# Where the second half's scatters stand: beside the block results, or all ahead of them

## The chip, the cores and the metric

The kernel runs on one core of a Trainium2 chip. The metric is the device time of one execution in microseconds (us), the median of several runs. The engines are named as in the profile: PE is TensorE (matmuls), PEld its weight loads, DVE is VectorE, ACT is ScalarE, POOL is GpSimd, SP is SyncE, which issues most DMAs. All engines run their own list of instructions in order, and wait for each other through semaphores.

## What is computed

The reference is a decoder of two layers over 64 sequences of 128 tokens with 128 features, each layer with self attention, cross attention and a feed-forward part, a layer norm behind each. The change lies in the first layer's feed-forward part, a mixture of eight experts, of which each token takes its best two, and one shared expert that all tokens take:

```
gate_out = x @ gate_w
top_v, top_i = top_k(gate_out, 2)
w = softmax over the two chosen, 0 elsewhere
out = sum over e of swiglu(x, ew1[e], ew2[e], ew3[e]) * w[:, e]
out = out + swiglu(x, sw1, sw2, sw3)
x = layernorm(x + out)
```

where `swiglu(x, w1, w2, w3)` is `(h * sigmoid(h) * (x @ w2)) @ w3` with `h = x @ w1`.

## The kernel before

The whole network is one program of stages; `experts_sparse` is the one that matters here. It computes only the two chosen experts of each token, by sorting the tokens into blocks of 128 slots that all belong to one expert.

First, DVE works out from the logits where each token goes: `idx[0]` is the slot of a token's best expert, `idx[1]` that of its second best, for each of the 64 sequences (`nseq`). The sequences are in two halves of 32 (`hseq`), and each half has its own 72 blocks (`few`), so `nblocks` is 144 and the blocks of a half need the scatters of that half alone.

Then three kinds of work follow, each engine having its own list:

- **Scatters** (L2178, POOL). `scatter(h, n)` writes the 128 rows of one sequence of half `h` into `slots` in device memory by an indirect DMA. A half has 64 of them, 32 for the best experts and 32 for the second best. Between the two sets the token's label and weight in `routed_x` are changed (L2174, L2176), for which POOL waits until the first 32 have landed. Each counts up the semaphore `scattered[h]`.
- **The shared expert** (`shared`, on PE, ACT, DVE; SP stores its result, L1876). It takes 32 steps, one for each pair of sequences. In a step PE makes `h` and `hu` (L1911, four matmuls each), ACT takes the tanh of `h` (L1991), DVE makes the gated product (L2108, L2113), PE multiplies by the third weight (L1919), and DVE adds the rest (L2118). PE works two steps ahead; ACT waits for PE through the semaphore `h_ps`. It needs no slot and no scatter.
- **The blocks** (`step`, on PE, ACT, DVE, SP and POOL). For each of the 144 blocks SP loads 128 slots into `xb`, one of eight buffers (L1881), PE turns them (L1976) and makes `h` and `hu` with the block's expert (L1949, L1952), ACT takes the tanh (L1999), DVE makes the product (L2127, L2132), PE turns it (L1961), ACT copies it (L2003), PE multiplies by the third weight (L1969), ACT scales it by the token's weight into `ob`, one of four buffers (L2007), and POOL writes the rows to their tokens' places in `results` by an indirect DMA (L2187). PE, ACT and DVE come to the blocks when their lists are through with the shared expert. The first 16 and the last few blocks are written out, the others run in a loop of eight.

POOL's list sets where the scatters stand. Before, the 64 of the first half come first, then for each of the first 64 blocks one scatter of the second half and the block's result, then the results of the other 80 blocks. POOL waits for `ob_sb` before each result. SP waits for all of `scattered[0]` before its first block load, behind all of the shared expert's stores, and for all of `scattered[1]` before block 72.

Of the kernel before, what the change touches and what calls it, by code (L numbers as in the profile page):

```python
# [1772 lines left out]
def experts_sparse(K, D, tag, routed, nseq):  # L1773
# [16 lines left out]
    with ExitStack() as ctx:  # L1790
# [75 lines left out]
        with nc.Block(no_gpsimd_drain=True) as block:  # L1866
            @block.sync
            def _(sp):
                sp.dma_start(route[:], D["c_route"]).then_inc(consts_in, 16)
                sp.dma_start(token[:], D["c_token"]).then_inc(consts_in, 16)  # L1870
                for t, name in enumerate(("t_gate", "t_up", "t_down")):
                    sp.dma_start(tern[t], D[name]).then_inc(late_in, 16)
                sp.dma_start(causal, D["c_causal"]).then_inc(late_in, 16)
                def store(u):
                    need(sp, added, u.done())
                    sp.dma_start(shared_rows[u.n][:, :, 2, :], of_pair(acc[:], u)).then_inc(shared_out, 16)  # L1876
                pipeline(sp, store, ring, pairs, 0, ring, pairs, pairs)

                def step(b):
                    need(sp, kept[b.slot], (b - deep).landed())  # L1880
                    sp.dma_start(xb[b.slot][:], slot_blocks[b.n]).then_inc(xb_in[b.slot], 16)  # L1881
                sp.wait_ge(scattered[0], 16 * nseq)
                pipeline(sp, step, deep, nblocks, 0, deep, few, few)
                sp.wait_ge(scattered[1], 16 * nseq)
                pipeline(sp, step, deep, nblocks, few, few, nblocks, nblocks)
                sp.wait_ge(shared_out, 16 * pairs)
                for i in range(deep):
                    sp.wait_ge(kept[i], 16 * len(range(i, nblocks, deep)))
# [274 lines left out]
            @block.gpsimd  # L2163
            def _(pool):
                K.clear(pool)
                pool.wait_ge(placed, 4)
                pool.wait_ge(K.emptied, 16 * (nblocks // BLANKS))

                def scatter(h, n):
                    k, s = n // hseq, h * hseq + n % hseq  # L2170
                    if n == hseq:
                        there = slice(h * hseq, (h + 1) * hseq)
                        pool.wait_ge(scattered[h], 16 * hseq)
                        pool.tensor_scalar(x[:, there, P:P + 1].bitcast(U32), token[:, there].rearrange("p (s a) -> p s a", a=1),  # L2174
                                           1, None, ALU.add).then_inc(relabelled, 1)
                        pool.tensor_copy(x[:, there, P + 1:P + 2], p2[:, there, :]).then_inc(relabelled, 1)  # L2176
                        pool.wait_ge(relabelled, 2 * h + 2)
                    pool.indirect_dma_start(slots, bass.IndirectOffsetOnAxis(idx[k][:, s:s + 1], 0), x[:, s, :],  # L2178
                                            None).then_inc(scattered[h], 16)

                for n in range(nseq):
                    scatter(0, n)
                for b in range(nblocks):
                    if b < nseq:
                        scatter(1, b)
                    pool.wait_ge(ob_sb, b + 1)
                    pool.indirect_dma_start(results, bass.IndirectOffsetOnAxis(xb[b % deep][:, P:P + 1].bitcast(U32), 0),  # L2187
                                            ob[b % ring][:], None).then_inc(kept[b % deep], 16)
                for i in range(deep):
                    pool.wait_ge(kept[i], 16 * len(range(i, nblocks, deep)))  # L2190
                pool.dma_reset()
# [78 lines left out]
```

## Time and profile before

| | |
|---|---|
| median of 3 runs | 2801.65 us (2795.28 to 2804.2) |
| profiled execution, its own time | 2807.06 us |
| its span, first to last instruction | 2805.3 us |
| PE busy | 2554.0 us (91%) |
| DVE, ACT, POOL busy | 1849.7, 1728.6, 1396.3 us |
| POOL, scatters L2178 | 128, 123.2 us busy |
| POOL, block results L2187 | 144, 138.4 us busy, 233.6 us idle before them |
| from the first scatter to the last block result | 1149.82 to 1684.91 us |

A row of the timeline gives start, length, engine, line, operation and what it writes from what it reads; neighbours of one kind are merged (x4 is four of them). In brackets stands how long the engine was idle before it and what ended that: an instruction whose end had just moved the semaphore, "issue" where the profile shows nothing that the engine waited for, and "remote" where the semaphore moved and no instruction of this core had just ended. A stretch is given in us from the span's start. PEclk is the granted share of TensorE's full clock.

### The profile page before, as it was taken

The numbers are of one execution on the slowest core, as the hardware profiler recorded it, in microseconds if no ns is written. First come the engines' busy times: TensorE is split into PE (matmuls) and PEld (weight loads), VectorE is DVE, ScalarE is ACT, GpSimd is POOL, SyncE is SP. The second block draws the span as 40 slices with busy tenths as digits, with TensorE's granted clock in tenths as the row PEclk, the third lists the DMA queues.
The fourth block names the chain that finished last, engine by engine and source line by source line (L and its number), as shares of the span: only waits on it lengthen the run. The fifth ranks groups of instructions, "written<-read, shape, count | busy, mean of one in ns | idle before, by whom it ended". The sixth has DMA issues, their size and how long they took to land. (4 is left out here: it accounts for less than half of the span.)

```text
span 2805.3 us, 96096 instructions
## 1 busy us (share of the span) xinstructions
PE 2554.0 (91%) x29930; PEld 2038.5 (73%) x30057; DVE 1849.7 (66%) x5434; ACT 1728.6 (62%) x6375; POOL 1396.3 (50%) x2914
## 2 busy tenths in 40 slices
PE   7999999999999999448777989999999899999995
PEld 6888887677777776337555776888888688888884
DVE  3556554688888886325223445888888578888886
ACT  4666664455555554002334664888888688888873
POOL 2333332343433433440655445777777456666664
PEclk9999999999999999669978999999999999999997
DMA  5323232111111111112222221111111111111100
GB/s 154 102 81 89 78 108 62 36 51 45 50 47 47 50 45 30 56 48 55 64 60 62 66 62 49 52 50 50 50 50 48 34 30 33 31 29 32 30 27 11
DMA packets 270163, 151.39 MB, mean 54 GB/s; under 512 B 51777, under 2 KB 263745, under 8 KB 270017
## 3 DMA queue, kind: packets, MB, share of 16 engines
q1 hardware_dynamic: 261312, 131.57, 17.4%
q0 software_dynamic: 8704, 17.97, 1.8%
q8 instruction: 79, 1.29, 0.2%
q14 instruction: 68, 0.55, 0.1%
HBM read 92.52 MB, written 48.51 MB: 50 GB/s over the span
## 5 line engine op out<-in xcount | busy, mean ns | idle before, releaser
L1196 ACT ACTIVATE pr<-psS,small 128x128 f32<-128x128 f32 x1024 | 365.8, 383 | 94.4 <-DVE small L1267 91.9
L1638 DVE TENSOR_REDUCE small<-psS 128x2 f32<-128x496 f32 x512 | 321.2, 669 | 88.2 <-PE psS L1497 87.0
L1590 ACT ACTIVATE pr<-psT 120x512 f32<-120x512 f32 (+1 forms) x384 | 215.0, 595 | 138.8 <-PE psT L1493 123.9
L1481 PE MATMUL psT<-cross_Qm,cross_xf 32*120 32x512 f32 (+1 forms) x768 | 292.1, 641 | 0.5 <-ACT pr L1590 0.2
L2187 POOL DMA_INDIRECT results<-experts_ob,experts_xb x144 | 138.4, 961 | 233.6 <-ACT experts_ob L2007 217.9
L1196 ACT ACTIVATION_READ_ACCUMULATOR pr<-psS,small 128x1 f32 x1024 | 225.9, 221 | 0.0
L2127 DVE SCALAR_TENSOR_TENSOR experts_bgh<-experts_bth,psS 128x256 f32<-128x256 f32 x144 | 60.6, 421 | 232.3 <-ACT experts_bth L1999 146.9
L1486 PE MATMUL psS<-cross_xf,cross_Qm 32*128 32x248 f32 x1024 | 204.9, 423 | 1.1 <-DVE small L1638 0.8
L1267 DVE TENSOR_REDUCE small<-psS 128x8 f32<-128x1024 f32 x128 | 156.7, 1224 | 61.6 <-PE psS L1160 61.6
L963 POOL TENSOR_SCALAR pr<-pr,small 128x120 f32<-128x120 f32 x512 | 178.8, 366 | 19.3 <-DVE small L917 19.3
L821 ACT ACTIVATE pr<-psS,small 128x120 f32<-128x120 f32 x512 | 178.6, 389 | 5.0 <-DVE small L936 5.0
L1497 PE MATMUL psS<-cross_xf,cross_Qm 32*128 32x248 f32 x1024 | 177.9, 372 | 0.0
L489 ACT ACTIVATE pr<-pr,small 128x48 f32<-128x48 f32 x512 | 166.8, 331 | 3.7 <-DVE small L556 3.7
L1119 PE MATMUL psT<-ident,pr 128*128 128x128 f32 x1024 | 162.0, 281 | 0.2
L1160 PEld LDWEIGHTS psS<-self_qk,self_Qm 32*128 32x128 f32 x2048 | 125.8, 188 | 46.1 <-issue 46.1
L2178 POOL DMA_INDIRECT slots<-routed_x,experts_idx x128 | 123.2, 962 | 65.8 <-issue 38.4
L1160 PE MATMUL psS<-self_qk,self_Qm 32*128 32x128 f32 x2048 | 150.4, 286 | 0.0
L475 ACT COPY self_Y<-psW 128x512 f32<-128x512 f32 x128 | 68.7, 589 | 127.0 <-PE psW L460 127.0
L1481 PE MATMUL psS<-cross_Qm,cross_xf 32*120 32x512 f32 (+1 forms) x256 | 144.0, 642 | 0.0
L1512 PEld LDWEIGHTS psW<-pr,cross_Vx 120*32 120x32 f32 (+1 forms) x4096 | 104.1, 110 | 52.8 <-issue 51.9
L1512 PE MATMUL psW<-pr,cross_Vx 120*32 120x128 f32 (+1 forms) x4096 | 138.3, 276 | 0.6 <-ACT pr L1590 0.6
L1590 ACT ACTIVATE pr<-psS 120x512 f32<-120x512 f32 (+1 forms) x128 | 76.1, 595 | 99.0 <-PE psT L1493 99.0
(330 smaller groups left out, 7996.9 us busy)
## 6 DMA issues: line engine op xcount, KB each, us to landing
self_parts<-results SPq DMA_DIRECT2D x64, 192.0 KB, 2.4
slots<-blank SPq DMA_DIRECT2D x18, 520.0 KB
experts_xb<-slots SPq DMA_DIRECT2D x144, 65.0 KB
self_near<-in_x SPq DMA_DIRECT2D x128, 64.0 KB, 1.8
between<-self_xo SPq DMA_DIRECT2D x128, 64.0 KB, 1.6
cross_x<-between SPq DMA_DIRECT2D x128, 64.0 KB, 1.8
cross_res<-between SPq DMA_DIRECT2D x128, 64.0 KB, 1.8
self_x<-in_x SPq DMA_DIRECT2D x64, 64.0 KB, 1.8
```

The lines of the kernel that those rows point to most:

```text
L489: last = act.activation(head(pr[e.slot], h), head(pr[e.slot], h), ACT.Exp, bias=nmax[e.slot % 2][:, h:h + 1], accum_out=tot[e.slot][:, h:h ...
L821: last = act.activation(pr[b.slot][:, i * P:i * P + CTX], S0[:, i * P:i * P + CTX], ACT.Exp, bias=nmax[b.slot % 2][:, i:i + 1], accum_out= ...
L963: last = pool.tensor_scalar(pr[w.slot][:, i * P:i * P + CTX], pr[w.slot][:, i * P:i * P + CTX], inv[w.slot][:, i:i + 1], 1.0, ALU.mult, AL ...
L1119: last = pe.transpose(W[half][:, n * P:(n + 1) * P], pr[t.slot % 4][:, (4 * half + n) * P:(4 * half + n + 1) * P], K.ident[:])
L1160: last = pe.matmul(K.S[u.slot % 2][:, 512 * half + m * P:512 * half + (m + 1) * P], Qm[i.slot % 2][rows(g), m * P:(m + 1) * P], qk[i.slot] ...
L1196: last = act.activation(pr[e.slot % 4][:, cols], K.S[e.slot % 2][:, cols], ACT.Exp, bias=nmax[e.slot % 4][:, n:n + 1], accum_out=tot[k.slo ...
L1481: pe.matmul(to[0:size, :], xf[t.slot][rows(g), every][:, places[ck]], Qm[t.slot][rows(g), :], start=True, stop=False)
L1486: pe.matmul(to[:, 0:CTX + P], Qm[c.slot][rows(g), P * j0:P * j0 + P], xf[c.slot][rows(g), every], start=True, stop=True)
L1497: pe.matmul(to[:, 256:256 + CTX + P], Qm[c.slot][rows(g), P * j0 + P:P * j0 + 2 * P], xf[c.slot][rows(g), every], start=True, stop=True).t ...
L1512: last = pe.matmul(W1[rows(g), cols], Vx[t.slot][0:size, ck, g, 32 * j:32 * j + 32], PT[2 * ck + g // 2][0:size, 512 * (g % 2) + P * j:512 ...
L1590: act.activation(PT[k][0:sizes[ck], 512 * n:512 * n + 512], T[turn[2 * r + n]][0:sizes[ck], :], ACT.Exp).then_inc(exped, 1)
L1638: dve.tensor_reduce(nmax[c.slot % 2][:, J * sg[n] + j0:J * sg[n] + j0 + 2], src, AX.X, ALU.max, negate=True).then_inc(maxed, 1)
```

## The change

Both halves' scatters are issued in one loop ahead of the block results. Nothing else is changed: the scatters, the results and the waits are the same, and so are the lists of PE, DVE, ACT and SP. Lines behind the edit have numbers lower by one, so that the block results' L2187 is L2186 in the changed kernel.

```diff
-                for n in range(nseq):
-                    scatter(0, n)
+                for h in range(2):
+                    for n in range(nseq):
+                        scatter(h, n)
                 for b in range(nblocks):
-                    if b < nseq:
-                        scatter(1, b)
                     pool.wait_ge(ob_sb, b + 1)
                     pool.indirect_dma_start(results, bass.IndirectOffsetOnAxis(xb[b % deep][:, P:P + 1].bitcast(U32), 0),
                                             ob[b % ring][:], None).then_inc(kept[b % deep], 16)
```

How POOL's list begins in this stage, before (`slots<-` rows are scatters, `results<-` rows block results):

```order
L2163 UNCONDITIONAL_BRANCH
L128 ISA x54
L2178 DMA slots<-routed_x,experts_idx 18432x130 x32
L2174 TENSOR_SCALAR routed_x<-experts_token 128x32
L2176 COPY routed_x<-experts_p 128x32
L2178 DMA slots<-routed_x,experts_idx 18432x130 x33
L2187 DMA results<-experts_ob,experts_xb 25600x128
```

And now:

```order
L2163 UNCONDITIONAL_BRANCH
L128 ISA x54
L2178 DMA slots<-routed_x,experts_idx 18432x130 x32
L2174 TENSOR_SCALAR routed_x<-experts_token 128x32
L2176 COPY routed_x<-experts_p 128x32
L2178 DMA slots<-routed_x,experts_idx 18432x130 x64
```

The 33rd scatter of the first block's place was the first of the second half; now 31 more of them follow it at once.

The middle of the second half's scatters on POOL, before, where the label is changed between two block results:

```order
L2178 DMA slots<-routed_x,experts_idx 18432x130
L2187 DMA results<-experts_ob,experts_xb 25600x128
L2174 TENSOR_SCALAR routed_x<-experts_token 128x32
L2176 COPY routed_x<-experts_p 128x32
L2178 DMA slots<-routed_x,experts_idx 18432x130
L2187 DMA results<-experts_ob,experts_xb 25600x128
```

And now, to the end of the stage:

```order
L2174 TENSOR_SCALAR routed_x<-experts_token 128x32
L2176 COPY routed_x<-experts_p 128x32
L2178 DMA slots<-routed_x,experts_idx 18432x130 x32
L2186 DMA results<-experts_ob,experts_xb 25600x128 x144
L1866 UNCONDITIONAL_BRANCH
```

The relabelling and the last 32 scatters have moved ahead of the first block result, and the 144 results stand in one row.

## Rows read from the trace of the kernel before

**Rows 1.** Stretches: length; busy us of PE, PEld, DVE, ACT, POOL; clock, DMA share, GB/s.

```profile
1149.82:1158.41 8.59, 5.27 (x22) 4.54 (x23) 6.78 (x11) 0.60 (x1) 6.76 (x7) 0.80 0.14 47
1158.41:1234.05 75.64, 15.08 (x64) 11.61 (x62) 4.29 (x8) 1.79 (x3) 56.57 (x61) 0.57 0.17 57
...
1242.85:1311.10 68.25, 67.76 (x400) 62.05 (x400) 43.91 (x79) 14.33 (x24) 0.00 (x0) 0.96 0.17 49
1322.84:1524.22 201.38, 146.36 (x699) 111.56 (x698) 53.05 (x126) 77.40 (x253) 121.17 (x128) 0.85 0.24 62
1524.22:1684.91 160.69, 144.39 (x867) 115.71 (x866) 68.86 (x173) 99.32 (x313) 76.86 (x80) 1.00 0.21 64
```

**Rows 2.** Timeline of POOL in the experts' stage.

```profile
1149.82 1.43 POOL L2178 DMA_INDIRECT slots<-routed_x,experts_idx  x1 [27.11 <-DVE routed_x L2093]
...
1191.79 0.35 POOL L2174 TENSOR_SCALAR routed_x<-experts_token 128x32 uint32<-128x32 uint32 x1 [1.41 <-DMA slots<-routed_x,experts_idx]
...
1233.09 0.96 POOL L2178 DMA_INDIRECT slots<-routed_x,experts_idx  x1 [0.30 <-issue]
1322.84 0.96 POOL L2187 DMA_INDIRECT results<-experts_ob,experts_xb  x1 [88.79 <-ACT experts_ob L2007]
...
1332.37 0.96 POOL L2187 DMA_INDIRECT results<-experts_ob,experts_xb  x1 [2.27 <-ACT experts_ob L2007]
...
1522.96 0.96 POOL L2178 DMA_INDIRECT slots<-routed_x,experts_idx  x1 [0.30 <-issue]
...
1527.04 0.96 POOL L2187 DMA_INDIRECT results<-experts_ob,experts_xb  x1 [1.86 <-ACT experts_ob L2007]
```

**Rows 3.** Busy time by stretches of ACT's L1991 alone (x: steps started).

```profile
1158.41:1234.05 75.64, 1.79 (x3) 0.57 0.17 57
...
1242.85:1311.10 68.25, 14.33 (x24) 0.96 0.17 49
...
1158.41:1166.90 8.49, 0.60 (x1) 1.00 0.25 78
...
1191.50:1234.05 42.55, 0.60 (x1) 0.50 0.16 54
```

**Rows 4.** Timeline of ACT in the shared expert.

```profile
1168.53 0.60 ACT L1991 ACTIVATE experts_th<-psS 128x512 f32<-128x512 f32 x1 [9.51 <-remote]
1201.47 0.60 ACT L1991 ACTIVATE experts_th<-psS 128x512 f32<-128x512 f32 x1 [32.35 <-remote]
1241.38 1.08 ACT L1991 ACTIVATE experts_th<-psS 128x512 f32<-128x512 f32 x2 [39.31 <-remote]
...
1306.87 0.60 ACT L1991 ACTIVATE experts_th<-psS 128x512 f32<-128x512 f32 x1 [2.02 <-PE psS L1911]
```

**Rows 5.** Timeline of PE in the shared expert: the matmuls of `h`.

```profile
1162.52 1.03 PE L1911 MATMUL psS<-routed_xT,e 128*128 x4
...
1170.11 2.07 PE L1911 MATMUL psS<-routed_xT,e 128*128 x4 [3.07 <-DVE experts_gh L2108]
```

**Rows 6.** Timeline of DVE in the shared expert.

```profile
1234.45 0.69 DVE L2113 TENSOR_TENSOR experts_gu<-experts_gh,psS 128x512 f32<-128x512 f32 x1 [31.66 <-remote]
...
1243.67 0.68 DVE L2108 SCALAR_TENSOR_TENSOR experts_gh<-experts_th,psS 128x512 f32<-128x512 f32 x1
```

**Rows 7.** Timeline of PE in the first blocks.

```profile
1326.77 0.69 PE L1949 MATMUL psS<-e,experts_xbT 128*128 x2 [0.26 <-issue]
```

**Rows 8.** Timeline of ACT in the first blocks.

```profile
1329.97 0.38 ACT L1999 ACTIVATE experts_bth<-psS 128x256 f32<-128x256 f32 x1 [1.17 <-PE psS L1949]
1331.45 0.37 ACT L2003 COPY experts_bguT<-psS 128x256 f32<-128x256 f32 x1 [1.10 <-remote]
```

**Rows 9.** Timeline of POOL at the last block results: one of them.

```profile
1680.08 0.96 POOL L2187 DMA_INDIRECT results<-experts_ob,experts_xb  x1 [1.20 <-ACT experts_ob L2007]
```

## The prediction

> **What bounds the kernel now.** The page's list of groups is read first, because the change touches one engine's list only. GpSimd (POOL) issues 128 scatters (L2178) and 144 result writes (L2187), each 0.96 us of its time and 0.30 to the next in a row (the page's list, in the table above; [rows 2]). A table by stretches comes second [rows 1]; its cuts are POOL's own times [rows 2]. The reader is to see four stretches. From 1149.82 to 1234.05 POOL issues the 64 scatters of the first half back to back, one per 1.26 us, and TensorE (PE) is nearly idle: 15 us busy out of the 75.6 from 1158.41 on, at a granted clock of 0.57 of the full. From 1242.85 to 1311.10 POOL does nothing and PE is busy 67.8 of 68.3 us: that is the shared expert. From 1322.84 to 1524.22 the first 63 intervals between block results pass with one scatter in each: 201.4 us, 3.20 us a block. From 1524.22 to 1684.91 the other 80 pass without a scatter: 160.7 us, 2.01 us a block, PE busy 90%.
>
> Why is PE idle in the first stretch? The program lets the shared expert run beside the scatters; only the blocks need the slots. Yet of its 32 steps (one L1991 on ScalarE, ACT, per pair of sequences) only three start between 1158.41 and 1234.05, while 24 start in the 68 us after 1242.85 [rows 3]. ACT's rows show what they wait for: the step at 1168.53 had waited 9.5 us, the one at 1201.47 32.4, the one at 1241.38 39.3, released by "remote" [rows 4]. That word stands where the semaphore moved and no instruction had just ended. The matmuls that these steps read are older by far: the one at 1201.47 reads the four of 1162.52, which ended at 1163.55, and the one at 1241.38 those of 1170.11, ended at 1172.18 [rows 5]. So the work was done, and the word that it was done came 38 and 69 us later, while POOL issued without a pause. After 1242 the steps follow each other every 2.62 us, 2.02 of waiting for the matmuls and 0.60 of work (1306.87) [rows 4]. VectorE (DVE) shows the same once, a start at 1234.45 after 31.7 us of "remote", right after POOL's last scatter [rows 6].
>
> In the first block stretch the pattern repeats on a small scale. From 1322.84 POOL issues back to back until 1330.10, and then waits 2.27 us for the next result [rows 2]. The matmuls of 1326.77 end at 1327.46 [rows 7], but L1999 on ACT, which reads what they made, starts only at 1329.97 (its row names L1949 because the next block's matmuls had just ended), and the copy behind it waits 1.1 us more for "remote" [rows 8]; that wait ends when POOL has stopped. So I read this as one fact: **back-to-back indirect DMAs hold up the signals of finished matmuls**, and gaps on POOL let them through.
>
> **The change part by part.** It adds no instruction and takes none away; 64 scatters and one relabelling (L2174, L2176) move from between the block results to the front of them, on POOL's list alone. SP's list is as before: the shared stores, then the block loads, of which the second half waits for the second half's scatters, which are now long landed.
>
> The second batch is a copy of the first: 84.2 us from 1149.82 to the end of the scatter of 1233.09, with the relabelling's pause inside, 1.41 us of it for the landing [rows 2]. Its first DMA follows in 0.3 us rather than coming cold (1.43 against 0.96 us), so 84.0, from 1234.05 to about **1318.1**.
>
> What does the shared expert do meanwhile? If the signals ran freely it would end at 1311.1 as before. By my reading they don't: in the first batch three steps started in 75.6 us, and two in the 67.2 us after 1166.9 (the starts of 1168.53 and 1201.47), which scaled to 84.0 us are 3.3 and 2.5. I take **3 steps**, worth 3 x 2.62 = 7.9 us. The lag of 7.3 us between the last scatter and ACT's release (1234.05 to 1241.38) follows the second batch as it followed the first. So the shared expert ends 84.0 - 7.9 = **76.1 us later**, at about 1387, and the first result, which is 11.7 us behind it (1311.1 to 1322.84, SP's first loads among that), comes at about 1399. Bounds: no step at all, +84.0; twice as many, +68.3.
>
> The blocks then run without scatters. The first 16 are written out ahead of the loop, as the last few are behind it; the last are 2.2 us apart, 1.20 of waiting and 0.96 of issue (1680.08) [rows 9]. I take 16 x 2.2 = 35.2 and 47 at the second stretch's 2.01 = 94.5, together 129.7 where 201.4 stood: **-71.7 us**. Bounds: all 63 at 2.01, -74.8; all at 2.2, -62.8, which I hold for unlikely, since the 80 measured intervals contain those last ones. That POOL's gaps do not close there: 0.96 us of issue in a 2.01 us block, and PE's granted clock reads 1.00 in that stretch against 0.85 in the mixed one [rows 1]; the full 2.4 GHz is thus inside the 2.01 that I use.
>
> What had hidden the 64 moved scatters so far? Nothing: they cost 1.19 us a block on the path. What would hide them now is the shared expert, and that is the cover that fails. Sum: +76.1 - 71.7 = **+4.4 us**. The profiled execution took 2807.06 us (span 2805.3), so 2811.5; it lies 5.4 us over the median of the runs, 2801.65, and on that the sum gives **2806**. The next late thing is PE itself in the blocks, as now.
>
> One rule of the Trainium skill speaks against this reading. A row of DVE right behind the scatters has the length of a later one, 0.69 us at 1234.45 against 0.68 at 1243.67 [rows 6], so no operation is slowed; only its start is. The page "SBUF — State Buffer", section "Who interferes with whom", holds that only the port pair shared by VectorE and GpSimd causes contention, and says "PE and ACT never wait on anyone." By that rule nothing on POOL could hold back a shared step that reads PSUM, and the kernel would come out as in the first rival. ACT's waits of 32 and 39 us in [rows 4] do not fit it.
>
> **The rivals.** *The scatters are covered.* The stall belongs to something that happens once in the first batch (the loops of ACT and DVE are entered there, at about 1164), and the second batch runs beside a shared expert that goes on at 2.62 us a step. The batch ends at 1318.1, before the first result of 1322.84, and the whole 71.7 us is won: 2730. For it: seven scatters ran up to 1158.41 [rows 1] with everything on time. Against it: the blocks' stretch, long after any loop entry, shows the same late starts, and its pace changes exactly at the last scatter (1522.96), not elsewhere.
>
> *The signals come through thinner delays.* At the start of the stall ACT still got one step in 8.5 us (1158.41 to 1166.90) [rows 3]; at that rate 10 steps pass in 84 us, the shared expert ends 84.0 - 26 = 58 us later, and the sum is -14: 2788. Against it: the waits grew in the first batch, 9.5, 32.4, 39.3.
>
> *Nothing comes through (slower).* Place: the shared expert between 1234 and 1318. The second batch starts with a backlog already waiting and no pause but one; if it ends with the same step pending, the delay is the full 84.0 and the sum +12.3: 2814. It is slower by over 8.4 us from the point at which fewer than 1.5 steps pass (84.0 - 2.62 n - 71.7 = 8.4). For it: the last 42.5 us of the first batch let one step through [rows 3].
>
> *The blocks stay slow.* The 3.20 us a block come from something else in the first 64 blocks than the scatters; then only the 76 us remain: 2878. Against it: the second half's slots begin with block 72, and the pace changes nine results earlier, with the last scatter (1522.96; the first result with no scatter ahead of it starts at 1527.04) [rows 2].
>
> **How the numbers follow.** I give my forecast 0.60, the covered scatters 0.07, the thinner delays 0.11, nothing through 0.20, slow blocks 0.02. A measurement of this kernel can tell about 0.3%, 8.4 us, from no change. The forecast's own range is -6 (six steps and 2.01 throughout: 68.3 - 74.8) to +13 (three steps and 2.2: 76.1 - 62.8), most of it within the 8.4; I count 0.02 of its 0.60 as faster, 0.07 as slower. Faster: 0.07 + 0.10 of the thinner delays + 0.02 = 0.19. Slower: 0.17 of "nothing through", 0.07 and 0.02 = 0.26. Same: 0.55. The range leaves out the covered scatters, the slow blocks, half of the thinner delays and some 0.05 of the tails: from 2801.65 - 15 to 2801.65 + 16, so 2787 to 2818.
>
> **What the profile after would show.** Right: POOL's scatters in one run from about 1150 to 1318 with two short pauses; PE idle and at half its clock for most of that time, ACT's "remote" waits adding up to roughly twice the present 81 us; about 11 or 12 shared steps started by 1326, the last near 1383; the first result near 1399, then 2.0 us a block throughout, the last near 1689. Wrong, and by how much: shared steps 2.6 us apart between 1234 and 1318 (the first rival), or results over 3 us apart with no scatter left (the last). If the shared expert ends at about 1370 or at 1395, only the number of steps in the second batch was misjudged.

## The result and the profile after

The changed kernel takes **2816.97 us** (median of 6 runs, 2811.41 to 2818.26), the kernel before 2802.31 beside it (6 runs, 2795.28 to 2804.85): a ratio of 1.0049, 95% interval 1.0039 to 1.0059. That is 14.7 us slower. The time lies in the range given (2787 to 2818), 1.0 us from its upper end; but the likeliest case, no change within 0.3%, did not come true, since the whole interval lies above 1.003. The profiled execution took 2818.26 us (span 2816.5), against 2807.06 (2805.3) before. The two traces thus show 11.2 of the 14.7 us; the profiled execution of before lies 4.8 us over its kernel's median and the one after 1.3 over its own, which is the rest.

The table by stretches of the changed kernel (length; busy us of PE, PEld, DVE, ACT, POOL; clock, DMA share, GB/s) is cut at POOL's own times: first batch of scatters, second batch, from its end to ACT's release, the rest of the shared expert, the first 63 intervals between block results, the other 80. It answers to [rows 1].

```profile
1148.47:1231.66 83.19, 25.83 (x102) 20.28 (x100) 12.79 (x21) 2.98 (x5) 62.57 (x66) 0.65 0.18 57
1231.66:1314.66 83.00, 11.70 (x32) 8.59 (x32) 3.42 (x6) 1.20 (x2) 62.08 (x66) 0.50 0.17 55
1314.66:1328.55 13.89, 0.00 (x0) 0.00 (x0) 0.14 (x1) 0.00 (x0) 0.00 (x1) 0.50 0.01 5
1328.55:1390.50 61.95, 60.93 (x361) 55.90 (x362) 40.38 (x72) 13.62 (x23) 0.00 (x0) 0.96 0.17 49
1402.42:1534.97 132.55, 116.96 (x697) 93.18 (x695) 53.05 (x126) 80.09 (x253) 60.49 (x63) 1.00 0.22 63
1534.97:1695.77 160.80, 145.45 (x869) 117.27 (x868) 68.88 (x173) 99.77 (x313) 77.08 (x80) 0.99 0.22 63
```

The second row is the change: PE is busy 11.7 of 83.0 us, at a granted clock of 0.50 (the 1.2 GHz level), and ACT gets two operations done. The fifth is what it buys: 63 blocks in 132.6 us instead of 201.4, PE at its full 2.4 GHz. The third is the surprise. Nothing runs on PE, ACT or POOL for 13.9 us after the last scatter has ended.

ACT's timeline in the shared expert (start, us, engine, line, operation; in brackets the idle time before it and what ended it) answers to [rows 4].

```profile
1183.99 0.60 ACT L1991 ACTIVATE experts_th<-psS 128x512 f32<-128x512 f32 x1 [20.59 <-remote]
1218.41 0.60 ACT L1991 ACTIVATE experts_th<-psS 128x512 f32<-128x512 f32 x1 [33.82 <-remote]
1263.27 0.60 ACT L1991 ACTIVATE experts_th<-psS 128x512 f32<-128x512 f32 x1 [44.26 <-issue]
1308.19 0.60 ACT L1991 ACTIVATE experts_th<-psS 128x512 f32<-128x512 f32 x1 [44.33 <-remote]
1328.55 1.09 ACT L1991 ACTIVATE experts_th<-psS 128x512 f32<-128x512 f32 x2 [19.76 <-remote]
...
1386.87 0.60 ACT L1991 ACTIVATE experts_th<-psS 128x512 f32<-128x512 f32 x1 [2.02 <-PE psS L1911]
```

Every shared step in the second batch waits 44 us, and regularly so: 1263.27 to 1308.19 is 44.9 us. What they wait for is far older, as in [rows 5]. PE's timeline, the matmuls of `h` behind two of those steps:

```profile
1219.88 2.07 PE L1911 MATMUL psS<-routed_xT,e 128*128 x4 [8.31 <-issue]
...
1264.74 2.07 PE L1911 MATMUL psS<-routed_xT,e 128*128 x4 [8.08 <-issue]
```

PE works two steps ahead: it may write a step's `h` once the step two before it has been read from the same buffer. So the four of 1219.88, which follow ACT's step of 1218.41 and ended at 1221.95, belong to the step two further on, that of 1308.19, which reads them 86 us later; and those of 1264.74, ended at 1266.81, are read at 1328.55. The profile models the end of a matmul, but PE's list runs in order, and its next matmuls behind those of 1219.88 started long before 1308.19:

```profile
1252.88 2.07 PE L1911 MATMUL psS<-routed_xT,e 128*128 x4 [30.93 <-issue]
```

DVE's timeline, which answers to [rows 6], shows the same wait for PE, and a prompt start where it waits for ACT:

```profile
1252.14 0.69 DVE L2113 TENSOR_TENSOR experts_gu<-experts_gh,psS 128x512 f32<-128x512 f32 x1 [32.41 <-remote]
...
1296.97 0.69 DVE L2113 TENSOR_TENSOR experts_gu<-experts_gh,psS 128x512 f32<-128x512 f32 x1 [32.38 <-remote]
...
1308.94 0.69 DVE L2108 SCALAR_TENSOR_TENSOR experts_gh<-experts_th,psS 128x512 f32<-128x512 f32 x1 [10.95 <-ACT experts_th L1991]
...
1328.41 0.69 DVE L2113 TENSOR_TENSOR experts_gu<-experts_gh,psS 128x512 f32<-128x512 f32 x1 [18.79 <-remote]
```

The late starts of both engines taken together, 1252.14, 1263.27, 1296.97, 1308.19, lie 11.1, 33.7 and 11.2 us apart, one or three times 11.2: a grid with four places to a step. A step has three signals of PE (`h_ps`, `hu_ps`, `out_ps`); what the fourth place is, these rows don't say. L2108 of 1308.94, in contrast, starts 0.15 us behind the end of ACT's operation.

POOL's timeline, which answers to [rows 2] and [rows 9]: the last scatter, the first block result, the one that closes the first 63 intervals, and the last.

```profile
1313.70 0.96 POOL L2178 DMA_INDIRECT slots<-routed_x,experts_idx  x1 [0.30 <-issue]
1402.41 0.96 POOL L2186 DMA_INDIRECT results<-experts_ob,experts_xb  x1 [87.75 <-ACT experts_ob L2007]
...
1534.97 0.96 POOL L2186 DMA_INDIRECT results<-experts_ob,experts_xb  x1 [1.52 <-ACT experts_ob L2007]
...
1695.77 1.29 POOL L2186 DMA_INDIRECT results<-experts_ob,experts_xb  x1 [0.30 <-issue]
```

The trace's own sum: the scatters start 1.35 us earlier; the first result comes 253.9 us behind the first scatter instead of 173.0, **+80.9**; the first 63 intervals take **-68.8**; the other 80 take +0.1. Together +10.9, and the last result starts at 1695.77 instead of 1684.91.

### The profile page after: what moved, and what is told of

The parts are those of the page before. It is cut to its first block and busy times, and to the rows that moved or that the text cites. A ratio compares the mean times of both kernels' runs of the same rounds, so it can differ in the third digit from the quotient of the medians.

```text
span 2816.5 us, 96096 instructions
## 1 busy us (share of the span) xinstructions
PE 2528.5 (90%) x29930; PEld 2021.0 (72%) x30057; DVE 1850.7 (66%) x5434; ACT 1734.1 (62%) x6375; POOL 1401.3 (50%) x2914
## 3 DMA queue, kind: packets, MB, share of 16 engines
q0 software_dynamic: 8704, 17.97, 1.8%
## 5 line engine op out<-in xcount | busy, mean ns | idle before, releaser
L2186 POOL DMA_INDIRECT results<-experts_ob,experts_xb x144 | 138.9, 964 | 243.5 <-ACT experts_ob L2007 239.9
L1911 PE MATMUL psS<-routed_xT,e 128*128 (+1 forms) x256 | 74.2, 437 | 145.0 <-issue 86.5
L1911 PEld LDWEIGHTS psS<-routed_xT,e 128*128 128x128 f32 x256 | 52.7, 219 | 157.1 <-issue 96.8
L1991 ACT ACTIVATE experts_th<-psS 128x512 f32<-128x512 f32 x32 | 18.9, 596 | 230.1 <-remote 118.5
L475 ACT COPY self_Y<-psW 128x512 f32<-128x512 f32 x128 | 68.8, 589 | 126.8 <-PE psW L460 126.8
```

## Experiments

Theory: indirect DMAs issued back to back on POOL hold up PE's signals; a gap between them lets the signals through. Rivals: something else that goes with the scatters does it, namely SP's shared stores or other DMA traffic, POOL's being busy, or any DMA issue by POOL. The first four kernels were run once each beside a run of the kernel before of 2798.54 us. Lines that the edits add shift the line numbers by one or a few in some kernels.

### SP's shared stores held back until all scatters have landed

```diff
                 def store(u):
...
+                for h in range(2):
+                    sp.wait_ge(scattered[h], 16 * nseq)
                 pipeline(sp, store, ring, pairs, 0, ring, pairs, pairs)
```

> The changed kernel, with SP's stores of the shared expert held back until all 128 scatters have landed. In both traces the late signals begin with SP's first store (1158.62 us before, 1157.13 after), so the stores beside the scatters are a suspect. Theory (POOL's indirect DMAs alone hold up PE's signals): the shared expert still crawls, 9 to 12 steps started when the scatters end, time 2817 plus up to 20 for the stores that now come late, so 2815 to 2840. Rival (it takes SP's DMA beside POOL's): the shared expert runs at 2.6 us a step from 1153, all 32 steps have started by 1240, the first result comes at about 1345, time 2745 to 2765.

Measured: 2806.9 us. ACT's timeline in the second batch, with no store of the shared expert issued yet:

```profile
1250.33 0.60 ACT L1993 ACTIVATE experts_th<-psS 128x512 f32<-128x512 f32 x1 [44.19 <-remote]
1295.23 0.60 ACT L1993 ACTIVATE experts_th<-psS 128x512 f32<-128x512 f32 x1 [44.31 <-remote]
```

The crawl is the same to a tenth of a microsecond, 44.9 us a step, so the stores have no part in it. The time itself is below the 2815 to 2840 expected. Of the 11.4 us between this span and that of the changed kernel, 5.5 lie ahead of the first scatter (1143.01 instead of 1148.47); the first result comes 253.2 us behind the first scatter, as in the changed kernel (253.9).

### Arithmetic in place of the second half's scatters

```diff
+                    if h == 1:
+                        need(pool, spaced, n)
+                        pool.tensor_tensor(K.pr[3][:, 512:1024], K.wide[:, 0, :], K.wide[:, 1, :], ALU.add).then_inc(spaced, 1)
+                        return
                     pool.indirect_dma_start(slots, bass.IndirectOffsetOnAxis(idx[k][:, s:s + 1], 0), x[:, s, :],
                                             None).then_inc(scattered[h], 16)
...
```

`need(pool, spaced, n)` waits until the `n` operations before have ended. SP's two DMAs, the waits that go with them and the line that makes the semaphore `spaced` are left out of the cut, here and in the other kernels that use it. As this kernel and the next leave out the sorting of the second half, their outputs are not the network's; the blocks are as many and as large.

> The changed kernel, where POOL issues no scatter for the second half but 64 tensor_tensor of 128x512 in their place, one by one; the second half's rows are written in token order by two large DMAs of SP, ahead of the shared expert's stores, so its blocks are not sorted by expert. Theory (it takes the indirect DMAs): from POOL's last scatter on the shared expert runs at 2.6 us a step while POOL computes, ends at about 1312, the blocks at 2.06 us each, time 2730 to 2755. Rival (a busy POOL, through the ports that it shares): steps 30 us and more apart while POOL computes, time 2800 to 2820.

Measured: 2733.73 us. POOL computes without a pause for some 87 us, from 1233.09, and the shared expert runs beside it (POOL, then ACT):

```profile
1233.09 7.98 POOL L2186 TENSOR_TENSOR pr<-wide 128x512 f32<-128x512 f32 x6
```

```profile
1239.86 1.11 ACT L1997 ACTIVATE experts_th<-psS 128x512 f32<-128x512 f32 x2 [21.89 <-remote]
...
1250.81 0.60 ACT L1997 ACTIVATE experts_th<-psS 128x512 f32<-128x512 f32 x1 [2.02 <-PE psS L1917]
```

After the first batch's own delay (released at 1239.86) each step waits about 2.0 us for its matmuls, as undisturbed. A busy POOL holds nothing up.

### Plain DMAs in place of the second half's scatters

```diff
+                    if h == 1:
+                        pool.dma_start(slot_blocks[few + n], x[:, s, :]).then_inc(scattered[h], 16)
+                        return
                     pool.indirect_dma_start(slots, bass.IndirectOffsetOnAxis(idx[k][:, s:s + 1], 0), x[:, s, :],
                                             None).then_inc(scattered[h], 16)
```

> The changed kernel with the second half's 64 scatters as plain DMAs from POOL, one sequence's rows to one block in token order (the second half is not sorted by expert). The bytes, the queue and their number are the same, without the list of rows. Theory (whatever POOL issues as a DMA back to back holds the signals up): as the changed kernel, steps 30 to 45 us apart in the second batch, 2805 to 2820. Rival (it is the indirect form): the shared expert runs at 2.6 us a step in the second batch, blocks from about 1323, 2730 to 2755.

Measured: 2731.15 us. The same 64 transfers of 65 KB, from the same queue and at more than twice the rate (32 in 17.09 us, 0.53 us each):

```profile
1230.79 17.09 POOL L2179 DMA_DIRECT2D slots<-routed_x  x32
```

```profile
1237.54 1.11 ACT L1991 ACTIVATE experts_th<-psS 128x512 f32<-128x512 f32 x2 [30.27 <-remote]
1243.81 0.60 ACT L1991 ACTIVATE experts_th<-psS 128x512 f32<-128x512 f32 x1 [5.16 <-PE psS L1911]
...
1254.29 0.60 ACT L1991 ACTIVATE experts_th<-psS 128x512 f32<-128x512 f32 x1 [2.01 <-PE psS L1911]
```

The plain DMAs run until 1268.56, with a pause for the relabelling. The release, 6.7 us behind the last indirect DMA, and the steps fall into their time, and nothing is late. The page shows the same 8704 packets and 17.97 MB in POOL's queue for both kernels. So the theory as I wrote it for this run (any DMA that POOL issues back to back) fell and its rival came true: it is neither POOL's DMA issue as such nor the number of bytes and packets; it is the indirect form. What in that form does it, the list of rows, the scattered places or POOL's longer work on each, this run does not say.

### A gap behind each of the second half's scatters

```diff
                     pool.indirect_dma_start(slots, bass.IndirectOffsetOnAxis(idx[k][:, s:s + 1], 0), x[:, s, :],
                                             None).then_inc(scattered[h], 16)
+                    if h == 1:
+                        need(pool, spaced, n)
+                        pool.tensor_tensor(K.pr[3][:, 512:1024], K.wide[:, 0, :], K.wide[:, 1, :], ALU.add).then_inc(spaced, 1)
```

> The changed kernel, with a tensor_tensor of 128x512 on POOL (about 1.04 us, in SBUF alone) behind each of the second half's 64 scatters, so that no two of these follow each other within 0.3 us. Theory (gaps between indirect DMAs let PE's signals through): the scatters come one per 2.4 to 2.6 us until about 1390, the shared expert goes on at about 2.6 us a step from 1240 and is through by 1320; results then wait for POOL until 1390 and follow at 2.0 us, so 2800 to 2810. Rival (POOL being busy, with whatever, or the scatters at any pace hold the signals up): steps 30 to 45 us apart until 1390, then the rest, time 2870 to 2895.

Measured: 2801.25 us, with a longer batch (to 1388.6), but a free shared expert. POOL's and ACT's timelines:

```profile
1269.07 0.98 POOL L2179 DMA_INDIRECT slots<-routed_x,experts_idx  x1 [0.17 <-issue]
1270.09 1.28 POOL L2183 TENSOR_TENSOR pr<-wide 128x512 f32<-128x512 f32 x1
1271.54 0.98 POOL L2179 DMA_INDIRECT slots<-routed_x,experts_idx  x1 [0.17 <-issue]
```

```profile
1247.19 0.60 ACT L1992 ACTIVATE experts_th<-psS 128x512 f32<-128x512 f32 x1 [34.47 <-remote]
...
1252.46 0.60 ACT L1992 ACTIVATE experts_th<-psS 128x512 f32<-128x512 f32 x1 [1.96 <-PE psS L1912]
1255.08 0.60 ACT L1992 ACTIVATE experts_th<-psS 128x512 f32<-128x512 f32 x1 [2.02 <-PE psS L1912]
```

One indirect DMA per 2.47 us, and steps 2.62 us apart from about 1250 on.

### How long the gap must be: a filler of 128 and of 16 columns

The same edit with a smaller operation, run once each, beside a run of the kernel before of 2798.70 us.

```diff
-                        pool.tensor_tensor(K.pr[3][:, 512:1024], K.wide[:, 0, :], K.wide[:, 1, :], ALU.add).then_inc(spaced, 1)
+                        pool.tensor_tensor(K.pr[3][:, 512:640], K.wide[:, 0, 0:128], K.wide[:, 1, 0:128], ALU.add).then_inc(spaced, 1)
```

> As the spaced kernel, with a tensor_tensor of 128x128 (about 0.45 us) behind each of the second half's scatters in place of 128x512, so that they come one per about 1.8 us. Theory: if the signals come through in any gap of POOL's DMAs, the shared expert runs at 2.6 us a step from 1245 here too; the batch ends at about 1350, the first result at about 1351, 2760 to 2770. If the gap has to be longer, the steps stretch to 5 to 45 us and the first result comes behind 1390: 2800 to 2830.

> As the last, with a tensor_tensor of 128x16, so that the scatters come one per about 1.5 us. Theory: a gap that is shorter than one signal's needs lets some through: steps of 3 to 20 us in the batch, which ends at about 1330; 2750 if it is as free as with the long filler, 2780 to 2815 if not. Rival (the length of the gap does not matter, only that something stands between the scatters): free, about 2745.

Measured: 2761.8 and 2792.41 us. First the kernel with 128 columns, whose spaced scatters begin at 1235.14, POOL and ACT:

```profile
1269.12 0.98 POOL L2179 DMA_INDIRECT slots<-routed_x,experts_idx  x1 [0.17 <-issue]
1270.13 0.46 POOL L2183 TENSOR_TENSOR pr<-wide 128x128 f32<-128x128 f32 x1
1270.76 0.98 POOL L2179 DMA_INDIRECT slots<-routed_x,experts_idx  x1 [0.17 <-issue]
```

```profile
1255.35 0.60 ACT L1992 ACTIVATE experts_th<-psS 128x512 f32<-128x512 f32 x1 [44.19 <-remote]
1270.99 0.60 ACT L1992 ACTIVATE experts_th<-psS 128x512 f32<-128x512 f32 x1 [15.04 <-remote]
...
1281.29 0.60 ACT L1992 ACTIVATE experts_th<-psS 128x512 f32<-128x512 f32 x1 [2.11 <-PE psS L1912]
1283.90 0.60 ACT L1992 ACTIVATE experts_th<-psS 128x512 f32<-128x512 f32 x1 [2.01 <-PE psS L1912]
```

Then ACT with the filler of 16 columns, where POOL issues one indirect DMA per 1.41 us:

```profile
1277.65 0.60 ACT L1992 ACTIVATE experts_th<-psS 128x512 f32<-128x512 f32 x1 [5.10 <-remote]
1284.71 0.60 ACT L1992 ACTIVATE experts_th<-psS 128x512 f32<-128x512 f32 x1 [6.46 <-remote]
```

| time from one indirect DMA to the next | a shared step every |
|---|---|
| 1.26 us (changed kernel) | 44.9 us |
| 1.41 us (16 columns) | 1.7 to 10.7 us, about 5 (13 starts from 1264 to 1330) |
| 1.64 us (128 columns), from about 1275 on | 2.6 us |
| 2.47 us (512 columns) | 2.62 us |

The effect falls off steeply. With 0.15 us more between the scatters most of the delay is gone, with 0.38 us all of it, but only once what was late has come in: with 128 columns one step still waits 44.19 us, and the last long wait ends 36 us after the spacing began (1270.99); with 512 columns it ends after 13 us (1234.67 to 1247.19). The kernel with 128 columns issues as many scatters ahead of the blocks as the changed kernel and 64 operations more, and yet takes 37 us less than the kernel before: the order of the change can win; without gaps the cover fails.

### Half of the moved scatters

```diff
-                for h in range(2):
-                    for n in range(nseq):
-                        scatter(h, n)
+                for n in range(nseq):
+                    scatter(0, n)
+                for n in range(hseq):
+                    scatter(1, n)
                 for b in range(nblocks):
+                    if b < hseq:
+                        scatter(1, hseq + b)
```

> One half of the change alone: 32 of the second half's 64 scatters ahead of the block results, the other 32 beside the first 32 blocks. Theory: the batch is 40.4 us longer, of which one or two steps of the shared expert (2.6 to 5.2 us) come back, the lag behind the last scatter is 7 to 14 us as in the two traces, and 32 blocks lose 1.1 us each, 35 us: 0 to +9 against before, 2800 to 2811, about half of the change's +13.8. Rival (the loss of the change comes from the second relabelling or from the block stage and not from the batch): the whole +14 or nothing.

Measured: 2802.52 us (10 runs, 2797.8 to 2805.49) beside 2796.02 (13 runs), ratio 1.0016 [1.0004, 1.0029]. That is +6.5 us, about half of the change's +14.7. POOL's row of the last scatter ahead of the first block result, and ACT's release:

```profile
1275.21 1.07 POOL L2178 DMA_INDIRECT slots<-routed_x,experts_idx  x1 [0.28 <-POOL routed_x L2176]
```

```profile
1285.57 1.09 ACT L1991 ACTIVATE experts_th<-psS 128x512 f32<-128x512 f32 x2 [40.82 <-remote]
```

The scatter of 1275.21 is the 97th (the one that stands beside the first block, behind the relabelling); it ends at 1276.28, 9.3 us ahead of the release, and the 96th at 1273.03, 12.5 us ahead of it. Counted the same way, from the end of the last scatter ahead of the first result, the lag was 6.8 and 6.7 us behind 64 scatters (arithmetic, plain DMAs), 7.3 behind 65 (before), and 13.3 and 13.9 behind 128 (late stores, the changed kernel). It grows with the batch, but I have no run that says what sets it.

### The kernel before, with its scatters paced by the shared expert

If spacing is what matters, the first half's scatters should be spread over the shared expert instead of being issued ahead of it. Here each of them, in the kernel before, waits until a number of shared steps are done: one scatter per step, three per two steps, or two per step.

```diff
                 for n in range(nseq):
+                    need(pool, added, min(n, pairs))
                     scatter(0, n)
```

The other two have `min(2 * n // 3, pairs)` and `min(n // 2, pairs)` there. (Steps come in pairs of sequences, so `pairs` is 32.)

> The kernel before, with one wait more on POOL: scatter n of the first half waits until n pairs of the shared expert are finished (32 at most), so one scatter per step of 2.62 us, the other 32 back to back behind them. The second half's scatters stand beside the block results as before. Theory (indirect DMAs that follow each other within 0.3 us hold up PE's signals, spaced ones do not): the shared expert runs at 2.6 us a step from 1153 and ends at about 1240, the last scatter of the first half at about 1284, the first result at about 1296 instead of 1322.8; -27 us, 2765 to 2785. Rival (each scatter costs its 1.2 us wherever it stands, as in the comparison of before and after): 2795 to 2815.

> As the last, with three scatters of the first half per two steps of the shared expert, 48 beside it and 16 behind. Theory: if half a step's pause in every 5.2 us is enough for the signals, the first result comes at about 1274, -49 us, 2745 to 2765; if pairs of scatters already hold a signal for a step, the steps stretch and it is nearer to the last kernel, 2765 to 2790. Rival (1.2 us each wherever they stand): 2795 to 2815.

> As the last, with two scatters per step, all 64 beside the shared expert: 2.52 us of POOL in a step of 2.62. Theory: hardly a gap is left, so the signals come late again and each step waits for the pause that the pacing itself makes; steps of 3 to 5 us, the shared expert through at 1260 to 1300, first result 1272 to 1312, 2750 to 2795. If it ran freely it would be 2730. Rival: 2795 to 2815.

| kernel | median us (4 runs) | ratio to before [95%] | last shared step on ACT | first result |
|---|---|---|---|---|
| one per step | 2769.87 | 0.990 [0.9874, 0.9925] | 1230.86 | 1291.29 |
| three per two | 2749.15 | 0.9823 [0.9799, 0.9848] | 1231.8 | 1271.14 |
| two per step | 2747.31 | 0.9816 [0.978, 0.9852] | 1243.3 | 1266.29 |

All three lie clear of the rival's 2795 to 2815. The third came out 2.7 us below the 2750 to 2795 expected, with 3.1 us a step on the average. With one scatter per step the shared expert keeps its pace to its last step, beside the scatters (ACT, then POOL):

```profile
1230.86 0.60 ACT L1991 ACTIVATE experts_th<-psS 128x512 f32<-128x512 f32 x1 [2.02 <-PE psS L1911]
```

```profile
1231.39 0.96 POOL L2178 DMA_INDIRECT slots<-routed_x,experts_idx  x1 [1.66 <-DVE routed_xT L2118]
```

The other 32 scatters are then left over and run alone. With two per step they are nearly all covered, at the price of some late steps (5.56 us of waiting at 1239.90). The stretch of scatters and shared expert together:

```profile
1147.20:1253.98 106.78, 87.11 (x498) 75.39 (x496) 56.02 (x100) 17.38 (x30) 62.54 (x66) 0.97 0.26 79
```

In the kernel before, the same work is spread from 1149.82 to 1311.10 [rows 1], 161.3 us against 106.8, and PE's granted clock is 0.97 here where it fell to 0.57 there. This version beats both kernels, the one before by 1.8%.

### A filler beside the blocks, too

The paced kernel still has the second half's scatters beside the blocks, at 3.15 us a block. If those 3.15 are late signals as well, a gap there might win some of it.

```diff
                     if b < nseq:
                         scatter(1, b)
+                        need(pool, spaced, b)
+                        pool.tensor_tensor(K.pr[3][:, 512:640], K.wide[:, 0, 0:128], K.wide[:, 1, 0:128], ALU.add).then_inc(spaced, 1)
```

The other kernel has 16 columns in place of 128.

> The kernel with two scatters per step of the shared expert, and in the block stage a tensor_tensor of 128x128 (0.45 us) on POOL behind each scatter that stands beside a block, so that one of the two gaps per block is some 0.65 us wide, as in the run where the signals came through. Theory (late signals, not POOL's own time, are what makes these blocks 3.15 us against 2.52 of POOL's issue): 2.9 us a block, -16 us over 64 blocks against the same kernel without it (2747), so 2725 to 2740. Rival (POOL's own time and the four result buffers set the 3.15, more work on POOL costs its length): +20 to +30, 2765 to 2780.

> As the last with a tensor_tensor of 128x16 (0.23 us), a gap of some 0.4 us per block. Theory: the signals come through part of the time; between 2.7 and 3.15 us a block, 2718 to 2750. Rival (POOL's own time): +10 to +15, 2755 to 2765.

Measured: 2745.34 us (4 runs; ratio to before 0.981 [0.9785, 0.9835]) and 2750.24 (0.9822 [0.9797, 0.9847]); against the 2747.31 without filler no difference can be told. The blocks' first 63 intervals take 195.1 and 198.4 us, against 198.6. Neither expectation came true as written: the filler neither gains nor costs. POOL's waits in that stretch say where its 30 us went (total us, times, longest), first two per step without filler, then with 128 columns:

```profile
POOL results L2188 <- ACT experts_ob L2007: 52.6, 24, 11.0
```

```profile
POOL results L2191 <- ACT experts_ob L2008: 22.1, 13, 10.6
```

Less the longest in each, which stands ahead of the first result, POOL waits 41.6 us for results without filler and 11.5 with it, 30.1 us less; 63 fillers of 0.46 us are 29.0. The gaps thus take nearly all the waits away, which fits late signals in the blocks, but POOL's own list is then 2.90 us (0.98 + 0.17, 0.96 + 0.30, 0.46 + 0.03) of the 3.10 us a block and sets the pace:

```profile
1311.11 0.96 POOL L2179 DMA_INDIRECT slots<-routed_x,experts_idx  x1 [0.30 <-issue]
1312.10 0.47 POOL L2189 TENSOR_TENSOR pr<-wide 128x128 f32<-128x128 f32 x1
1312.73 0.98 POOL L2191 DMA_INDIRECT results<-experts_ob,experts_xb  x1 [0.17 <-issue]
1314.02 0.96 POOL L2179 DMA_INDIRECT slots<-routed_x,experts_idx  x1 [0.30 <-issue]
```

That the waits which went were late signals, and not waits that any longer list would have filled, these two kernels cannot tell apart. It stays open.

## Why the prediction was right in its steps and short in its sizes

**Signals held up by back-to-back indirect DMAs: right, and shown.** The effect stayed without SP's stores, it was gone with arithmetic or plain DMAs on POOL in place of the scatters, and the series of gaps turned it off step by step. The prediction had argued it from the rows alone. The runs narrow it: the indirect form does it and plain DMAs don't, and at 1.64 us apart it does no harm once the late signals are in.

**The second batch: right, but for a slip in counting.** 84.0 us were predicted from the last scatter of the first; it took 83.0. The 84.2 us read for the first batch hold 65 scatters, not 64: the row of 1233.09 is the first of the second half, which stood ahead of the first result before the change, too. So 63 scatters and not 64 moved, and both batches were taken one scatter (1.27 us) too long.

**Three steps pass: right in the sum, not in its place.** At the release ACT starts steps 7 and 8 in the kernel before, and steps 10 and 11 in the changed one, so three steps were saved. But only two of them lie in the second batch (1263.27, 1308.19); the third is the first batch's, which had five starts instead of four. I had scaled the first batch's rate, with its quick beginning; the second has a steady 44.9 us a step, for which 83 us have room for two.

**The lag behind the last scatter: the term that failed.** I let 7.3 us follow the second batch "as it followed the first". It was 13.9 us (1314.66 to 1328.55), +6.6 us. The prediction gave this term no bounds of its own. Nor did any of its rivals carry it. The late stores' 13.3 us behind as many scatters show that it was no accident of one run, and the half batch's 9.3 lie between. Only 9 steps had started by 1326, where the prediction had 11 or 12.

**The shared expert and the first result.** Predicted +76.1 us, measured +80.9 behind the first scatter: the lag's +6.6, less 1.0 of the first batch (83.2 instead of 84.2) and 1.0 of the second, most of it the slip in counting, and +0.2 that the steps after the release do not account for. The last shared step starts on ACT at 1386.87 where the text said near 1383, the first result at 1402.41 where it said 1399.

**The blocks without scatters: right in kind, 2.9 us short.** Predicted 129.7 us, measured 132.55. The 16 of the front took 36.2 us instead of 35.2 (2.26 us each), the 47 of the loop 96.35 instead of 94.5 (2.05 instead of 2.01). It lies inside the bounds given (2.01 to 2.2 throughout).

**The sum.** By the trace +10.9 instead of +4.4: +4.8 in the first term, +2.9 in the second, and -1.3 for the earlier first scatter. Both misses go the same way, and they carry the result across the 8.4 us that separate "slower" from "the same". I had 0.55 on the same and 0.26 on slower. That the time still lies in the range is in part luck: against the 2801.65 us that the sum started from it is +15.3 us, above the forecast's own range of -6 to +13, and only the width left for the rivals, to +16, takes it in.

**The rivals.** The covered scatters (2730) fell: steps did not go on at 2.62 us. The thinner delays (2788) fell: the waits grew to 44 us. The slow blocks (2878) fell: the pace is 2.1 us a block. "Nothing comes through" gave 2814, close to the time measured, but by the wrong mechanism: three steps were saved, and what they won (7.9 us) went to the lag (6.6).

The Trainium skill's page "SBUF — State Buffer", section "Who interferes with whom", says "PE and ACT never wait on anyone." That section is about the engines' ports to SBUF, and of ports no run here contradicts it: no operation on ACT or DVE was slowed, only its start (L2113 takes 0.69 us at 1252.14 and at 1328.41, L1991 0.60 throughout). What failed is the wider reading that the prediction set against its own, that nothing on POOL could hold back a shared step. ACT waits 118.5 us for "remote" and another 44.3 put down to "issue" between 1148 and 1330, and runs free as soon as the same transfers are plain DMAs:

```profile
ACT experts_th L1991 <- remote: 118.5, 4, 44.3
ACT experts_th L1991 <- issue: 44.3, 1, 44.3
```

## What to carry to other kernels

When an engine's idle time ends in "remote" long after the instruction that it waits for has ended, look at what GpSimd issues in that time: a run of indirect DMAs without gaps was not free cover for PE, ACT and DVE here (44.9 us a step instead of 2.62), even though no data of theirs depended on it. Spread such a run over the work beside it, by a wait on that work's own progress or by a small operation between two of them (1.64 us from one to the next was enough here, once 36 us had passed), rather than issue it in one go. And where a stall's length is carried over from one place to another in a sum, give its recovery bounds too: the recovery nearly doubled here when the batch did.

## What the runs showed of the hardware

- Indirect DMAs of 128 rows, one per 1.26 us from GpSimd, held back the starts that depend on PE's finished matmuls: in the second batch on a grid of 11.2 us, in one case 86 us behind the end of the matmuls. 32 plain DMAs of the same size in 17.09 us did nothing of the kind, nor did 64 operations of 128x512 on GpSimd, 1.35 us each, in a row.
- Between 1.26 and 1.64 us from one to the next the effect goes from nearly total to none (44.9, about 5, 2.6 us a step, the last after the 36 us in which the late signals came in).
- The release lags behind the last indirect DMA by 6.7 to 7.3 us after 64 or 65 of them, by 9.3 after 97 and by 13.3 to 13.9 after 128.
- Only starts that wait for PE were late; DVE behind ACT started within 0.15 us. PE, idle for 71 of 83 us, had a granted clock of 0.50 there, and 1.00 in the blocks that follow.
- Open: why the indirect form alone does it, what sets the 11.2 us and the lag, and how much of the 3.15 us of a block with a scatter beside it is the same effect.
